# Four kernel stages fused on one core: x's part of z written by ScalarE into a second pair of PSUM banks, one bank for up products, three or four fp32 products a step

**Trace summary.** How to read it: one execution, slowest core, us unless ns; L and a number is a source line. 1 busy time by engine, 2 the same in 40 slices (tenths; PEclk the granted TensorE clock), 3 DMA queues, 4 the chain that set the end, 5 groups by cost and what they waited for, 6 DMA issues and landing times.

```text
span 1392.0 us, 59186 instructions
## 1 busy us (share of the span) xinstructions
PE 1300.1 (93%) x23833; PEld 1149.4 (83%) x23833; DVE 1122.8 (81%) x8300; ACT 646.3 (46%) x2738; POOL 0.4 (0%) x5
## 2 busy tenths in 40 slices
PE   7999999999999999999999999999999999967543
PEld 6888888889898888988888888888888888856443
DVE  4888888888888888888968878787787878878775
ACT  2444455555555555554434444544544444433332
POOL 0000000000000000000000000000000000000000
PEclk7999999999999999999999999999999999975555
DMA  4364120010100101100110010100101010010000
GB/s 128 112 220 141 62 94 11 11 48 11 49 11 18 41 11 56 40 11 11 40 62 18 10 62 10 49 16 10 55 10 48 25 46 19 16 57 2 9 2 9
DMA packets 30334, 57.84 MB, mean 42 GB/s; under 512 B 3352, under 2 KB 13164, under 8 KB 29292
## 3 DMA queue, kind: packets, MB, share of 16 engines
q1 hardware_dynamic: 29644, 53.77, 11.4%
q10 hardware_dynamic: 416, 0.31, 0.1%
HBM read 34.67 MB, written 19.40 MB: 39 GB/s over the span
## 4 chain that ended last, share of the span: by engine, by line
PE 82%; DVE 13%; ACT 2%; issue 1%; DVEq 0%
PE z_half L594 31%; PE up L594 19%; PE down L594 19%; PE z_rnn L594 7%; PE bulk L594 6%; DVE prod L1233 2%; DVE cell L1239 2%; ACT cell L975 2%; DVE zs L1227 2%; DVE h L1255 1%; DVE h_seq L1250 1%; DVE o_scaled L1244 1%; DVE h L1251 1%; DVE y L1309 0%; DVE rnn_zs L1283 0%
## 5 line engine op out<-in xcount | busy, mean ns | idle before, releaser
L594 PEld LDWEIGHTS z_half<-h,wh 128*128 128x128 f16 x16320 | 476.2, 97 | 159.5 <-DVE h L1255 103.6
L594 PE MATMUL z_half<-h,wh 128*128 128x16 f16 x16320 | 489.0, 170 | 71.7 <-DVE h L1255 69.7
L975 ACT ACTIVATE cell<-zs 128x32 f32<-128x32 f32 x1020 | 215.1, 229 | 499.2 <-DVE zs L1227 499.2
L1227 DVE TENSOR_REDUCE zs<-z_half 128x32 f32<-128x64 f32 x1020 | 212.4, 224 | 147.0 <-PE z_half L594 144.5
L594 PE MATMUL up<-x,up_w 128*128 128x256 f32 x1152 | 310.4, 392 | 0.0
L594 PE MATMUL down<-hid,down_w 128*128 128x256 f32 x1152 | 308.9, 391 | 0.0
L982 ACT ACTIVATE tanh_c<-cell 128x8 f32<-128x8 f32 x1024 | 213.6, 209 | 168.6 <-DVE cell L1239 128.4
L594 PEld LDWEIGHTS down<-hid,down_w 128*128 128x128 f32 x1152 | 205.2, 190 | 20.9
L594 PEld LDWEIGHTS up<-x,up_w 128*128 128x128 f32 x1152 | 204.9, 190 | 20.6
L1233 DVE SCALAR_TENSOR_TENSOR prod<-cell 128x16 f32<-128x16 f32 x1024 | 176.5, 172 | 54.2 <-ACT cell L975 10.0
L1255 DVE TENSOR_TENSOR h<-h_seq,h 128x8 f16<-128x8 f32 x1024 | 170.4, 166 | 26.7
(11 more groups left out here) (193 smaller groups left out, 718.0 us busy)
## 6 DMA issues: line engine op xcount, KB each, us to landing
expert_out<-y SPq DMA_DIRECT2D x36, 256.0 KB, 2.1
x_products<-y SPq DMA_DIRECT2D x30, 256.0 KB, 2.3
wh<-expert_out SPq DMA_DIRECT2D x28, 256.0 KB, 5.7
xz<-x_products SPq DMA_DIRECT2D x6, 1024.0 KB, 4.8
up_w<-in_L_cond_ew_dram SPq DMA_DIRECT2D x4, 1024.0 KB, 8.1
down_w<-in_L_cond_ew_dram SPq DMA_DIRECT2D x4, 1024.0 KB, 8.2
wx<-in_L_cond_Wx_dram SPq DMA_DIRECT2D x2, 1024.0 KB, 6.2
w<-expert_out SPq DMA_DIRECT2D x8, 256.0 KB, 2.9
```

Of the source, the lines that this page charges most:

```text
L594: return nc.tensor.matmul(out_ap, lhsT, rhs, start=start, stop=stop, skip_group_check=True)
L975: nc.scalar.activation(cell[:, m, 1:1 + GATES].rearrange("p g b -> p (g b)"), zs[:, m].rearrange("p g b -> p (g b)"), ACT.Tanh, scale=gate ...
L1227: nc.vector.reduce_sum(zs[:, m], z_of(slot, m).rearrange("p g a b -> p g b a"), AX_X).then_inc(zs_ready, 1)
```

**Starting point.**

| What | Value |
|---|---|
| Median of three runs | 1393.09 us |
| Profiled execution, its own time | 1393.89 us |
| Its span in the profile | 1392.0 us |
| TensorE (PE) busy | 1300.1 us, 93% |
| VectorE (DVE) busy | 1122.8 us, 81% |
| ScalarE (ACT) busy | 646.3 us, 46% |
| Mean granted TensorE clock | 0.94 of full |
| Granted clock in 40 slices, tenths | `7999999999999999999999999999999999975555` |

**Task.**

```python
x = x + lstm(x, h0=cond, L0_Wx, L0_Wh, L0_b)       # 256 steps: z = x_t Wx + b + h Wh; 4 gates; new c, new h
x = x + rnn(x, h0=cond, L1_Wx, L1_Wh, L1_b)        # 256 steps: h = tanh(x_t Wx + b + h Wh)
x = x + experts(x, cond, ...)                      # gates from means of x over time and from cond:
                                                   # top 2 of 4 experts, plus a shared one; each is
                                                   # gelu(x W1 + b1) W2 + b2, hidden width 1024;
                                                   # experts 1 and 2 skip a third of the time each
x = x + lstm(x, h0=cond, L3_Wx, L3_Wh, L3_b)       # 256 steps
```

**Patch.** The z banks are doubled: octet n of eight steps uses pair n mod 2. ScalarE writes x's part of an octet into the spare pair, with one activation of 128x512 per half, in steps of the octet before; the two products with the identity on TensorE go. The two banks needed come from the up products (one bank in place of two, so the next group waits for the GELU of the group just before; the down products follow one group behind and not three) and from a bulk bank. The early fills use three banks in place of four. Room in a step is counted in half products: six in the first LSTM, eight in the second; slots that held the lays are full slots now. The x products of the second LSTM begin at slot 18, not 20. The x rows of the first block are queued on the sync queue between the weights wh and wx, not on ScalarE's queue, and their transposes come after the first two groups of products of `first_h_product`. The last step of the first LSTM holds two products in place of three, the middle stage four and six in place of five and six. The warm-up has 13 products in place of 10.

```diff
-PRODUCTS_SLOT_3 = 20
+PRODUCTS_SLOT_3 = 18
-ROOM_FIRST = 3
-ROOM_SECOND = 4
-ROOM_LAST = 3
-MIDDLE_ROOMS = (5, 6)
-WARM_PRODUCTS = 10
+ROOMS_FIRST = (6, 6)
+ROOMS_SECOND = (8, 8)
+ROOM_LAST = 4
+MIDDLE_ROOMS = (9, 12)
+WARM_PRODUCTS = 13
...
     def other_products(u):
         if u < DRAIN:
-            slot = u % BLOCK
-            return 2 * (slot % LAID == LAID - 1) + (slot % LAID == RNN_LAG) + (first_h3_at(u) is not None)
+            return (u % LAID == RNN_LAG) + 2 * (first_h3_at(u) is not None)
         slot = (u - SECOND) % BLOCK
-        return 2 * (x_products_3_at(slot) is not None) + 2 * (slot % LAID == LAID - 1) + (slot == 1)
+        return 4 * (x_products_3_at(slot) is not None) + 2 * (slot == 1)
...
-    LAG = 3
+    LAG = 1
...
+    act_load = [2 * len(gelu_in[u]) + 2 * len(evac_in[u]) + len(act_fills[u]) for u in range(UNITS)]
+    lays_in = [[] for _ in range(UNITS)]
+    for o in range(2 * OCTETS):
...
+        for m in range(HALVES):
+            window = list(range(first + LAID * (i - 1) + 1, first + LAID * i - 1))
...
+            u = min(window, key=lambda u: (act_load[u] + (1 if (u - first) % BLOCK == 2 and o > OCTETS else 0), u))
+            act_load[u] += 1.6
+            lays_in[u].append((o, m))
...
-        z_banks = [psum("z_half0"), psum("z_half1")]
+        z_banks = [[psum(f"z_half{m}_{i}") for m in range(HALVES)] for i in range(2)]
         z1 = psum("z_rnn")
-        up_ps = [psum("up0"), psum("up1")]
+        up_ps = psum("up")
         down_ps = psum("down")
-        bulk = [psum("bulk0"), psum("bulk1")]
+        bulk0 = psum("bulk0")
+        bulk = [bulk0, z1]
+        start_banks = [z_banks[0][0], z_banks[1][0], z_banks[1][1], z_banks[0][1]]
+        early_banks = [bulk0, down_ps, up_ps]
...
             sp.dma_start(wh[:, 1], L0_Wh[P:D]).then_inc(wh_in, 16)
+            load_x(0)
             sp.dma_start(wx[:], L0_Wx.rearrange("(k p) n -> p k n", p=P)).then_inc(wx_in, 16)
...
-            def lay_xz(parity, slot, lstm, steps):
-                if steps > 0:
-                    pe.wait_ge(zs_ready, HALVES * steps)
-                for m in range(HALVES):
...
-                    mm(out_z, ident_z[:, lstm], xz[:, parity, 2 * m:2 * m + 2, slot:slot + LAID
-                                                   ].rearrange("p f t g b -> p t f g b"), True, False)
...
+                        if k == 0 and step % T in (1,) + tuple(range(LAID, T, LAID)):
+                            pe.wait_ge(lay_ready, HALVES * (step // LAID) + m + 1)
...
-                            if q >= 2:
-                                pe.wait_ge(hid_ready, q - 1)
+                            if q >= 1:
+                                pe.wait_ge(hid_ready, q)
...
-            transposes(0, up_ps[1])
             pe.wait_ge(vec_ready, 1)
             pe.wait_ge(wh_first_in, 16)
             pe.wait_ge(wh_in, 16)
             first_h_product(0)
             first_h_product(1)
+            transposes(0, up_ps)
             max_row(0)
...
+            def lay(o, m):
+                lstm, i = divmod(o, OCTETS)
+                n, at = divmod(LAID * i, BLOCK)
+                if i > 1:
+                    act.wait_ge(zs_ready, HALVES * z_before(LAID * (o - 1)))
...
+                source = xz[:, n % 2, m, at:at + LAID].rearrange("p t g b -> p (t g) b")
+                nc.scalar.activation(z_banks[o % 2][m][:].rearrange("p (c a b) -> p c a b", a=PARTS, b=B),
+                                     source[:, :, None, :].to_broadcast([P, LAID * GATES, PARTS, B]), ACT.Identity,
+                                     scale=lay_scale[:, 2 * lstm:2 * lstm + 1]).then_inc(lay_ready, 1)
...
-            for j in range(XTILES):
-                half = B // XTILES
-                act.dma_start(x_rows[:, j, :], x[half * j:half * (j + 1), 0:BLOCK, :]).then_inc(x_in, 16)
...
             first_gates()
             lstm_cell(0)
+            lay(0, 1)
...
                 if r is not None:
                     rnn_step(*r)
+                if s < T:
+                    for octet in lays_in[s]:
+                        lay(*octet)
...
             act.wait_ge(mid_act, 2)
+            act.wait_ge(mid_dve, 1)
+            lay(OCTETS, 0)
             act.wait_ge(mid_dve, 2)
```

More of the change, by code:

```diff
@@ L81, in cond_residual_kernel @@
     EARLY_FILLS = FILLS + 1
-    EARLY_BANKS = 4
+    EARLY_BANKS = 3
+    STORES = HALVES + 1
     BANK = 2 * TOK
@@ L159, in place, with place_early @@
         return unit
-    filled_in = []
+    early_order, free_from = [], []
     xT_unit[1] = -3
+    def place_early(n, fill):
+        nonlocal unit
+        if len(early_order) >= EARLY_BANKS:
+            unit = max(unit, free_from[-EARLY_BANKS])
+        early_order.append((n, fill))
+        if fill is None:
+            xT_unit[n] = place(3, ("x", n, None, 0))
+            for k in range(HALVES):
+                xT_in[xT_unit[n] + 1 + k].append((n, k))
+            free_from.append(xT_unit[n] + 3)
+            return
+        if fill == 0:
+            unit = max(unit, xT_unit[n] + 3)
+        for r in range(2 * HALVES):
+            fill_unit[n, fill] = place(2, ("fill", n, fill, r))
+        at, by_dve = fill_unit[n, fill], fill in (1, 3)
+        for j in range(2):
+            if by_dve:
+                dve_fills[at + 1 + j].append((n, fill, j))
+            else:
+                act_fills[at + 1].append((n, fill, j))
+        free_from.append(at + 3 if by_dve else at + 2)
     for n in range(1, BLOCKS):
@@ L165, in cond_residual_kernel @@
             if fill == 2 and n + 1 < BLOCKS:
[L166 to L178, removed]
+                place_early(n + 1, None)
+            place_early(n, fill)
     EARLY_END = unit + 1
+    EARLY_NO = {item: n for n, item in enumerate(early_order)}
     def act_filled(n, fill):
@@ L202, in cond_residual_kernel @@
         unit = max(unit, BLOCK * (c + 1) + RNN_LAG + 1, EARLY_END)
-        while len(products_in[unit]) >= room(unit):
+        while 2 * len(products_in[unit]) + 2 > room(unit):
             unit += 1
@@ L213, in cond_residual_kernel @@
         late = end["up", q] + 1
-        ok = late < begin["down", q] and (q + 2 >= GROUPS or late < begin["up", q + 2])
+        ok = late < begin["down", q] and (q + 1 >= GROUPS or late < begin["up", q + 1])
         gelu_in[late if ok else end["up", q]].append(q)
@@ L224, in cond_residual_kernel @@
                for c in range(1, BLOCKS) for e, slot in ((0, LOAD_SLOT - 1), (E, LOAD_SHARED_SLOT)))
+    OCTETS = T // LAID
+    act_load = [2 * len(gelu_in[u]) + 2 * len(evac_in[u]) + len(act_fills[u]) for u in range(UNITS)]
+    lays_in = [[] for _ in range(UNITS)]
+    for o in range(2 * OCTETS):
+        first = 0 if o < OCTETS else SECOND
+        i = o % OCTETS
+        if i == 0:
+            continue
+        for m in range(HALVES):
+            window = list(range(first + LAID * (i - 1) + 1, first + LAID * i - 1))
+            if o > OCTETS and i % (BLOCK // LAID) == 0:
+                window = [u for u in window if (u - SECOND) % BLOCK > PRODUCTS_SLOT_3 + 4 * (m + 1) + 1]
+            u = min(window, key=lambda u: (act_load[u] + (1 if (u - first) % BLOCK == 2 and o > OCTETS else 0), u))
+            act_load[u] += 1.6
+            lays_in[u].append((o, m))
     EARLY_ROWS = (("L0_b", GATES * HALVES), ("cond", B * HALVES), ("L1_b", HALVES))
@@ L277, in cond_residual_kernel @@
         up_half = sb("up_half", [P, 3])
-        z_scale = sb("z_scale", [P, 3])
-        ident_z = sb("ident_z", [P, 3, P])
+        ident_z = sb("ident_z", [P, P])
+        lay_scale = sb("lay_scale", [P, 3])
         unscale = sb("unscale", [P, 3])
         x_rows = sb("x_rows", [P, XTILES, D])
-        xz = sb("xz", [P, 2, FILLS, BLOCK, 2, B])
+        xz = sb("xz", [P, 2, HALVES, BLOCK, GATES, B])
         h_seq = sb("h_seq", [P, BLOCK, HALVES, B])
@@ L374, in cond_residual_kernel @@
         fill_ps, act_fill, dve_fill, xz_loaded = sem("fill_ps"), sem("act_fill"), sem("dve_fill"), sem("xz_loaded")
-        fill_stored = [sem(f"fill_stored{f}") for f in range(EARLY_FILLS)]
+        fill_stored = [sem(f"fill_stored{i}") for i in range(STORES)]
+        lay_ready = sem("lay_ready")
         z_ready, zs_ready, gates_ready, prod_ready, cell_ready, cell_tanh, h_parts, h_ready = (
@@ L412, in cond_residual_kernel, with z_of, fill_to @@
         assert LAID * Z_COLS == 512 and BLOCK % LAID == 0
-        def z_of(slot, m):
-            first = slot % LAID * Z_COLS
-            return z_banks[m][:, first:first + Z_COLS].rearrange("p (g a b) -> p g a b", a=PARTS, b=B)
+        def z_of(step, m):
+            first = step % LAID * Z_COLS
+            return z_banks[step // LAID % 2][m][:, first:first + Z_COLS].rearrange("p (g a b) -> p g a b", a=PARTS, b=B)
+        def fill_to(n, fill):
+            if fill == RNN_FILL:
+                return rnn_xz[:, n] if n < 2 else y[:, fill]
+            m = fill // 2
+            if n < 2:
+                return xz[:, n, m]
```

(136 more changed lines are left out.)

61 lines of the change are left out of this document (21 added, 40 removed).

**After the run.** Change in run time: +0.4%.

The changed kernel takes 1399.76 us (median of 7 runs, 1396.16 to 1406.87) against 1393.31 us before (7 runs): ratio 1.004, 95% interval 1.0023 to 1.0056. It is slower, by some 6 us or half a per cent.

The account below looks back on a forecast made before the run. The prediction took the LSTM's step, 512 times over, as the bound. Sum: 1393.1 - 5 (start) - 1 (middle stage) + 1 (ScalarE's second lays) - 1 (lays' waits for zs) = 1387 us, steps net about 0; range 1380 to 1394.

Parts of the forecast that it names:

- The step that failed: Full steps, both LSTMs: expert products take the lays' room, so a lay step becomes a full step of the same length.
- net of about 0 for the steps: Steps: some 37 fewer full steps; more tail steps cost at most 3.7 us, shorter tail steps give 4 us back.
- the lays and GELUs on ScalarE: Rival: they delay gates by 0.3 us in one step of eight; +18, 1411 us; chance of slower overall 0.12.
- The start: Start: x-row transposes go behind the wh products, so the row maximum comes about 5 us earlier and all that follows shifts.
- Between the LSTMs: Middle stage: two products fewer gain at most 1 us; ScalarE's second lay costs some 0.5 us.
- The tail: Steps behind expert work: 2.67 us against 2.56 full; 37 more cost 3.7 us, 0.05 us off about 85 returns 4.

**Why the prediction was wrong.**

The prediction was 1387 us, faster; measured were 1399.76 against 1393.31, slower.

**The main cause.** The x products of the second LSTM were moved from slot 20 to slot 18 of their block, ahead of the operation that makes their input. In four of the seven blocks VectorE does the ninth and last combine operation at the end of slot 18; TensorE, which works in order, stood 2.47 us for it each time with the recurrence's next z behind. With that one number put back the changed kernel took 1386.25 us against 1393.91 before (ratio 0.9934), and with that one number changed in the old kernel it took 1412.04 us (ratio 1.0123). By the medians it is worth 13 to 18 us, more than all else in the change. By the steps, the four stalls and the steps right behind them hold 15.57 us in the changed kernel and 11.8 us in the old one; most of what the old one's profile lost beside that, 6.9 us, is a stretch at half clock in the first LSTM, ahead of the moved products.

**The step that failed.** The prediction held that "the room of the lays is given to expert products, so a lay step becomes a full step of the same length" and went on to a net of about 0 for the steps. That is right for the ordinary step (2.615 us in both kernels), but it judged a step by its amount of work and left out the move of a product across its producer. The diff's first line says it; a look at the number of combine operations (one a slot from slot 10, nine of them) against slot 18 would have shown it before any trace. Of all causes of a slower end it named only the lays and GELUs on ScalarE, at 1411 us. That rival fell: ScalarE took on 86.3 us without moving the mean step, and the one up bank held TensorE up once, for 1.21 us (see the first LSTM below).

**What a stall costs.** The wait is not all of it. In the two stalls among expert work the granted clock fell to 0.50 during the 2.47 us of idle, and eight fp32 records took 4.0 us where they take 2.1. It need not fall: in the old kernel with the products moved it held through the same wait in two of the four blocks (four records in 1.13 us). In one execution with the wait filled by products that nobody reads it held both times, and that took 2.6 and 2.4 us off the two stalls. The page "TensorE: Matmul & The Clock Gate" of the Trainium skill, in Part 1 on the clock gate, says that the throttled state is the default and that activity releases it; around these gaps the traces agree, with records of 1.11 us for four before the gap and 2.08 us after, but in the last section the clock stays at half through 20 us without a gap.

**The start.** It was forecast to gain 5 us and gained 5.96: TensorE's wait for the x rows fell from 7.03 to 2.26 us and the row maximum came at 12.08 in place of 17.28. Timeline of the changed kernel:

```profile
11.18 1.12 PE L660 MATMUL up<-ident,x_rows 128*128 128x128 f32 x4 [2.26 <-DMA x_rows<-in_x_dram]
...
12.08 0.42 PE L710 MATMUL z_rnn<-ident,w_max 128*1 128x128 f32 x1
```

**Between the LSTMs.** Forecast were a gain of at most 1 us from two products fewer and a cost of 0.5 us for the second lay on ScalarE. By the steps it cost 0.63 us up to the first z and 2.31 us in steps 2 and 3, and both have to do with the clock. With the lay gone TensorE stood idle for 2.41 us ahead of the first z, and in the profile with that gap filled steps 2 and 3 took 2.1 us less. The 0.63 us hold a dip of the clock that the forecast didn't have either. The same up products, first in the changed kernel, then in the kernel with the gap filled (the fill stands behind them and can't have sped them up):

```profile
695.76 2.08 PE L647 MATMUL up<-x,up_w 128*128 128x256 f32 x4
697.70 1.13 PE L647 MATMUL up<-x,up_w 128*128 128x256 f32 x4
```

In the second profile, where the clock held, the stretch between the LSTMs took 20.10 us, against 21.38 in the changed kernel and 20.76 before: a gain of 0.66 us, near the forecast. Why the clock dips there in the changed kernel and not before is open; in both cases the products behind follow a run of small ones with 0.25 us of idle.

**The tail.** It was mis-sized too: forecast were 37 fewer full steps at a cost of 0.1 us each, 3.7 us, against 4 us gained, net about 0. Measured is a gain of 7.97 us for all steps outside the stalls and steps 2 and 3. The expert work ended at 1158 us in place of 1229, 30 steps sooner. The cost of 0.1 us came from counts of records in two windows (2.56 us a full step, 2.67 us a tail step, lays in both); by the starts of z a full step is 2.615 us and a tail step with its share of the lays 2.61, so more tail steps cost nothing. Without lays a tail step is 2.52 us even at half clock, 0.1 less than a full step at full clock. And at half clock a lay is dear. TensorE in the kernel before:

```profile
1318.86 1.03 PE L594 MATMUL z_half<-h,wh 128*128 128x16 f16 x32 [1.50 <-DVE h L1255]
1320.20 2.08 PE L594 MATMUL z_half<-xz,ident_z 128*128 128x256 f32 x4 [0.32 <-DVE zs L1227]
1322.07 1.05 PE L594 MATMUL z_half<-h,wh 128*128 128x16 f16 x32
```

The 2.08 us of lays overran the gap in the recurrence: this step and the next took 2.79 and 2.97 us in place of 2.52 each, 0.72 us an octet. Of the 7.97 us, 2.3 are gained in steps 166 to 195, which were full steps before, and 5.8 behind them, where 5.0 are seven octets at 0.72; 0.2 are lost ahead of them.

**The first LSTM.** It lost 0.95 us, which was not forecast. The first two groups of up products follow each other with no down product between, and with one bank the second group waited for the first GELU. That step took 3.76 us in place of 2.59. TensorE in the changed kernel, and below it the second group in the changed kernel with the x products at slot 20:

```profile
178.53 0.68 PE L647 MATMUL up<-x,up_w 128*128 128x256 f32 x2
180.42 0.70 PE L647 MATMUL up<-x,up_w 128*128 128x256 f32 x2 [1.21 <-ACT hid L1055]
...
180.51 1.22 PE L647 MATMUL up<-x,up_w 128*128 128x256 f32 x2 [1.22 <-ACT hid L1055]
```

The wait is the same, but in the second the clock fell at it. It fell there, or within two us, in three of the four profiles with the doubled z banks. Steps 58 to 60 together took 7.64 us before, 9.02 us in the changed kernel's profile and 10.43 to 11.18 us in the three others, so this one wait costs 1.4 us or up to 3.5.

With the x products put back the kernel took 1386.25 us, near the 1387 forecast, but that is partly luck: the tail gained 8 us where nothing was forecast, and the first LSTM, the turn between the two and the dips of the clock took much of it away again.

**What to carry to other kernels.**

When a change moves filler work within a schedule, check each moved item against the slot in which its input is made, in every block and not the typical one; on an engine that works in order one early item holds up the critical work behind it. Set the starts of the same step in the two kernels side by side: the mean step was equal to a hundredth of a microsecond here, and the whole loss stood in eight steps. And what is taken off TensorE near a wait may have been what kept its clock: look at what runs after the gap, and in more than one execution.

**What the runs showed of the hardware that was not expected.**

The time of one and the same kernel spread by 13 us (1382.27 to 1395.09 for the changed kernel with the x products at slot 20) without a change in its work. In the profile of one such execution TensorE's clock fell to half at about 620 us and stayed there for five steps of 4.03 us. Before it fell TensorE had been busy for 19.94 of 20 us; its weight loads had stood idle for 0.46 us ahead of the step in which it fell, but so they do at that step in the profiles where the clock held. Within them TensorE was never idle (20.00 of 20 us busy, clock 0.52). Here the product stream has become the bound; the timeline, TensorE alone:

```profile
626.59 1.05 PE L647 MATMUL z_half<-h,wh 128*128 128x16 f16 x32
627.49 0.36 PE L647 MATMUL z_rnn<-h,w 128*128 128x16 f16 x8
627.70 0.36 PE L647 MATMUL z_rnn<-rnn_h,w 128*128 128x16 f16 x8
627.91 1.00 PE L647 MATMUL bulk<-vec,wx 128*128 128x8 f32 x4
628.76 2.05 PE L647 MATMUL up<-x,up_w 128*128 128x256 f32 x4
630.61 0.54 PE L647 MATMUL z_half<-h,wh 128*128 128x16 f16 x13
```

The old kernel with the x products at slot 18 showed the same five steps at the same place (229 to 233); the other four profiles did not. The kernel before, too, has two runs near 1401 us among 25, with a mean clock of 0.932 where the others have 0.939 to 0.947; their steps are not known. The same page of the Trainium skill, in the same part, says that the window over which activity is judged is free-running, so that the number of slow products at a kernel's start varies by run; a spread in mid-kernel would fit that, but no run here shows the window, and why the clock stays low through busy steps is left open.

Two smaller things: the fp16 products of the recurrence hardly feel the half clock (32 records in 0.95 us at full and 1.02 to 1.05 at half), while an fp32 product doubles; and ScalarE writes a 128x512 PSUM bank from a broadcast source in 0.67 us, less than twice the 0.46 us that a GELU of 128x256 takes (another function with another source, so the two compare only roughly).
